# Rotations on GpSimd, and a re-ordered stage between attention and experts with accumulating transfers

### What is the reference?

```python
# x: (4, 1024, 512); 16 heads of 128; 64 experts, 8 of them for each token
def attn(x):                                    # x = layernorm(x)
    q = rmsnorm((x @ wq) heads) * q_norm_w      # before the rotation
    latent = x @ w_kv_down                      # (.., 128)
    v, k_rope, k_nope = latent @ wv, latent @ w_k_rope, latent @ w_k_nope
    q = concat(rope(q[..., :64]), q[..., 64:])
    k = rmsnorm(concat(rope(k_rope), k_nope)) * k_norm_w
    # rope: y1 = x1*cos + x2*sin, y2 = -x1*sin + x2*cos; half of the angles are 0
    p = softmax(causal(q @ k.T / sqrt(128)))
    return (p @ v) @ wo
def ffn(x):                                     # x = layernorm(x), 4096 tokens
    scores = sigmoid(x @ router.T); sc = scores + e_bias
    # best 4 of 8 groups by the sum of each group's two best; of those the best 8 experts
    w = scores[top8] / scores[top8].sum() * 2.5
    # a token's place in its expert is its rank by token; places from 256 on are dropped
    moe = sum_k w[k] * (silu(x @ w_gate[e]) * (x @ w_up[e])) @ w_down[e]
    return moe + (silu(x @ sh_gate) * (x @ sh_up)) @ sh_down
x = x + attn(layernorm(x));  x = x + ffn(layernorm(x))
```

### What was edited?

Three things are changed. The rotations move from VectorE to GpSimd, in four parts of two tiles, and the routing of a tile in the later groups of a batch starts a step earlier and sums later. In `route_last` TensorE's work is re-ordered: the logits, whose matmuls have 64 columns, alternate with sixths of a round of 512-column matmuls, the turns of four tiles come together, and from the second round on each quarter of the down product is followed by a sixth of a later round's gate and up product; ScalarE takes each part of a round as soon as it is made, VectorE chooses in another order and makes the second half's routing products itself. All eight rounds of the shared sum are added to the output in memory by accumulating transfers, after the last batch's own rows have been stored there; before, four rounds were, and four were added by VectorE to rows loaded or held and then stored. GpSimd issues all 64 table transfers in this stage, and the experts begin without any left.

```diff
...
@@ -514,11 +513,17 @@
+    def rotate_at(kind, n):
+
+        if kind.last:
+            return None
+        return {9: 0, 10: 1, 11: 2, 13: 3}.get(n) if kind.over else {7: 0, 9: 1, 11: 2, 13: 3}.get(n)
+
     Plan = namedtuple("Plan", "front normed turn logit choose slot prods sums entry")
...
-        return Plan(3, 5, 6, 8, 9, 12, 13, 14, 15) if kind.fresh else Plan(0, 2, 3, 5, 7, 10, 11, 12, 13)
+        return Plan(3, 5, 6, 8, 9, 12, 13, 14, 15) if kind.fresh else Plan(0, 2, 3, 5, 6, 10, 11, 14, 15)
@@ -666,9 +671,25 @@
+        def rotate(G, pair, opening=False):
+
+            u = PAIRS * G + pair
+            at = slice(2 * pair, 2 * pair + 2)
+            pool.wait_ge(S["qk_copied"], TILES * G + at.stop)
+            if not opening:
+                pool.wait_ge(S["rope_done"], 2 * u)
+            x = qk[:, at].rearrange("p t (w s) n -> p (t w) s n", s=PAIR)
+            x1, x2 = x[:, :, :, 0:ROT], x[:, :, :, HALF:HALF + ROT]
+            tab = [rope[:, k, at].rearrange("p t w n -> p (t w) n").unsqueeze(2).to_broadcast([P, 4, PAIR, ROT]) for k in range(4)]
+            for dst, src, k in ((prod[:, 0], x2, 1), (prod[:, 1], x1, 3), (x1, x1, 0), (x2, x2, 2)):
+                nc.gpsimd.tensor_tensor(dst, src, tab[k], ALU.mult).then_inc(S["rope_prod"], 1)
+            pool.wait_ge(S["rope_prod"], 4 * u + 4)
+            nc.gpsimd.tensor_tensor(x1, x1, prod[:, 0], ALU.add).then_inc(S["rope_done"], 1)
+            nc.gpsimd.tensor_tensor(x2, x2, prod[:, 1], ALU.subtract).then_inc(S["rope_done"], 1)
+
         def norm_qk(G, i):
             newton_qk(G, i)
-            pool.wait_ge(S["rope_done"], 2 * (NP * G + i) + 2)
+            pool.wait_ge(S["rope_done"], 2 * PAIRS * G + PARTS[i][1])
             pool.wait_ge(S["rn_made"], NP * G + i + 1)
@@ -711,21 +732,21 @@
                     products(R)
+                if rotate_at(kind, n) is not None:
+                    rotate(G + 1, rotate_at(kind, n))
                 if rms_at(kind, n) is not None:
...
         for i in range(NP):
+            for pair in range(PARTS[i][0] // 2, PARTS[i][1] // 2):
+                rotate(0, pair, opening=pair == 0)
             norm_qk(0, i)
...
         low_values(G, 2 * PAIRS - 1)
-        pool.wait_ge(S["entries_made"], 3 * ((BATCH - 1) * GROUPS + 1))
-        for j in range(TOPK):
-            scatter(j)
-        pool.wait_ge(S["scattered"], 16 * TOPK * ((BATCH - 1) * GROUPS + 1))
@@ -892,22 +913,6 @@
             nc.vector.tensor_reduce(ss[:, t, :], sq[:], AX.X, ALU.add).then_inc(S["sq_summed"], 1)
-
-        def rotate(G, i, opening=False):
-
-            at = slice(*PARTS[i])
-            n = 2 * (at.stop - at.start)
-            dve.wait_ge(S["qk_copied"], TILES * G + at.stop)
-            if not (opening and i == 0):
-                dve.wait_ge(S["rope_done"], 2 * (NP * G + i))
-            x = qk[:, at].rearrange("p t (w s) n -> p (t w) s n", s=PAIR)
-            x1, x2 = x[:, :, :, 0:ROT], x[:, :, :, HALF:HALF + ROT]
-            tab = [rope[:, k, at].rearrange("p t w n -> p (t w) n").unsqueeze(2).to_broadcast([P, n, PAIR, ROT]) for k in range(4)]
-            for dst, src, k in ((prod[:, 0, 0:n], x2, 1), (prod[:, 1, 0:n], x1, 3), (x1, x1, 0), (x2, x2, 2)):
-                nc.vector.tensor_tensor(dst, src, tab[k], ALU.mult).then_inc(S["rope_prod"], 1)
-            dve.wait_ge(S["rope_prod"], 4 * (NP * G + i) + 4)
-            nc.vector.tensor_tensor(x1, x1, prod[:, 0, 0:n], ALU.add).then_inc(S["rope_done"], 1)
-            nc.vector.tensor_tensor(x2, x2, prod[:, 1, 0:n], ALU.subtract).then_inc(S["rope_done"], 1)
@@ -1144,8 +1149,6 @@
                     rms(G + 1, rms_at(kind, n))
-                if n and rms_at(kind, n - 1) is not None:
-                    rotate(G + 1, rms_at(kind, n - 1))
                 between(n, 4)
...
@@ -1577,29 +1574,15 @@
-        def load_base(j):
-            if j > ADDED:
-                sp.wait_ge(base_out, 16 * (j - ADDED))
-            sp.dma_start(based[:], rows_of(m["sum_rows"], j)).then_inc(base_in, 16)
-
-        def store_base(j):
-            sp.wait_ge(S["base_made"], j - ADDED + 1)
-            sp.dma_start(rows_of(m["sum_rows"], j), rest(j)[:]).then_inc(base_out, 16)
-
         load_xs(1)
+        for q in quads:
+            sp.dma_start(rows_of(m["sum_rows"], FIRST + q), acc[:, q * QUAD:(q + 1) * QUAD]).then_inc(own_out, 16)
         for q in quads:
...
             sp.dma_start(rows_of(m["xn_rows"], FIRST + q), xn[:, q]).then_inc(S["xn_out"], 16)
-        load_xs(2)
-        load_base(ADDED)
-        for j in range(3, FIRST):
+        for j in range(2, FIRST):
             load_xs(j)
-        for j in range(ADDED, LAST):
-            store_base(j)
-            if j + 1 < FIRST:
-                load_base(j + 1)
         sp.wait_ge(S["xn_out"], 16 * QUADS)
-        sp.wait_ge(base_out, 16 * (LAST - ADDED))
@@ -1615,28 +1598,37 @@
             pool.wait_ge(S["down_copied"], QUAD * (j + 1))
+            if own(j) is not None:
+                pool.wait_ge(own_out, 16 * QUADS)
             nc.gpsimd.dma_start(rows_of(m["sum_rows"], j), downs[j % 2][:], accum_op=ALU.add).then_inc(added[j % 2], 16)
-        def table(i):
-            scatter_choice(m, i, sem("table_part"))
-
+        def table(first, last):
+            for i in range(first, last):
+                scatter_choice(m, i, sem("table_part"))
+
+        pool.wait_ge(sem("entries_made"), 3 * ((BATCH - 1) * GROUPS + 1))
+        for j in range(TOPK):
+            nc.gpsimd.indirect_dma_start(
+                m["slot_table"], bass.IndirectOffsetOnAxis(m["trow"][:, j:j + 1], 0), m["tentry"][:, j, :], None,
+                bounds_check=SLOTS - 1, oob_is_err=False).then_inc(sem("scattered"), 16)
+        products(0)
         add_down(0)
-        products(0)
+        pool.wait_ge(S["entries_made"], 3)
+        table(0, 4)
         add_down(1)
-        pool.wait_ge(S["entries_made"], 3)
-        for i in range(EARLY // 3):
-            table(i)
+        table(4, 12)
         add_down(2)
-        products(1)
+        table(12, 24)
         add_down(3)
-        for i in range(EARLY // 3, 2 * EARLY // 3):
-            table(i)
+        table(24, CHOICES // 2)
+        add_down(4)
         pool.wait_ge(S["entries_made"], 6)
-        for i in range(2 * EARLY // 3, EARLY):
-            table(i)
-        pool.wait_ge(sem("table_part"), 16 * EARLY)
-        for k in range(2):
-            pool.wait_ge(added[k], 16 * (ADDED // 2))
+        table(CHOICES // 2, CHOICES // 2 + 8)
+        add_down(5)
+        table(CHOICES // 2 + 8, CHOICES // 2 + 20)
+        add_down(6)
+        table(CHOICES // 2 + 20, CHOICES)
+        add_down(7)
...
@@ -1815,46 +1820,36 @@
-        def base(j):
-            dve.wait_ge(S["down_copied"], QUAD * (j + 1))
-            if own(j) is None:
-                dve.wait_ge(base_in, 16 * (j - ADDED + 1))
-            nc.vector.tensor_tensor(rest(j)[:], downs[j % 2][:], rest(j)[:], ALU.add).then_inc(S["base_made"], 1)
-
         means(0)
...
         means(1)
+        normed(1)
+        low_rows(1)
         inner_low(0)
-        normed(1)
+        choose(0)
+        ranked(0)
+        slot_rows(0)
+        onehots(0)
         inner(1)
-        low_rows(1)
         inner_low(1)
-        choose(0)
+        choose(1)
+        entries(0)
         inner(2)
-        slot_rows(0)
         inner_low(2)
-        onehots(0)
-        choose(1)
+        ranked(1)
+        slot_rows(1)
+        onehots(1)
         inner(3)
         inner_low(3)
-        entries(0)
-        slot_rows(1)
-        onehots(1)
+        products(1)
         inner(4)
...
         entries(1)
-        inner(5)
-        inner_low(5)
-        inner(6)
-        inner_low(6)
-        base(4)
-        inner(7)
-        inner_low(7)
-        base(5)
-        base(6)
-        base(7)
+        for j in range(5, LAST):
+            inner(j)
+            inner_low(j)
...
@@ -1891,19 +1886,22 @@
-        def gated(j):
+        def gated(j, u):
+
+            part = u // 2
+            if u == 0 and own(j) is None:
+                pe.wait_ge(xs_in[j % 2], 16 * (j // 2 + 1))
+            elif u == 0:
+                pe.wait_ge(S["low"], QUAD * (own(j) + 1))
+            dst, at = ((psX[0][:], slice(0, P)), (psX[1][:], slice(P, 2 * P)), (bank[0], slice(2 * P, GU)))[part]
+            if j and u % 2 == 0:
+                pe.wait_ge(S["set_copied"], 4 * (j - 1) + (1, 2, 4)[part])
             if own(j) is None:
-                pe.wait_ge(xs_in[j % 2], 16 * (j // 2 + 1))
-            else:
-                pe.wait_ge(S["low"], QUAD * (own(j) + 1))
-            for part, (dst, at) in enumerate(((psX[0][:], slice(0, P)), (psX[1][:], slice(P, 2 * P)), (bank[0], slice(2 * P, GU)))):
-                if j:
-                    pe.wait_ge(S["set_copied"], 4 * (j - 1) + (1, 3, 4)[part])
-                if own(j) is None:
-                    dst = dst.rearrange("p (t n) -> p t n", n=P)
-                for c in range(CHUNKS):
```

(148 more changed lines are left out.)

9 lines of the change are left out of this document (2 added, 7 removed).

### What did one profiled run look like?

One profiled execution on the slowest core, in us unless ns is written; L12 is line 12 of the kernel. 1 busy time (PEld: TensorE's weight loads), 2 busy tenths in 40 slices (PEclk: granted clock), 3 DMA queues, 4 the chain that ended last, 5 costly groups with the idle time before them and its releaser, 6 DMA issues. The chain is left out here.

```text
span 3672.4 us, 71507 instructions
## 1 busy us (share of the span) xinstructions
PE 3175.4 (86%) x20864; PEld 2762.3 (75%) x20864; DVE 2550.9 (69%) x5934; ACT 1747.5 (48%) x4075; POOL 1589.8 (43%) x2921
## 2 busy tenths in 40 slices
PE   3499999898888887888888888999888975999997
PEld 1388888788777886788888778888877754787776
DVE  2476777767777776777777867777876445777775
ACT  2255555555455444454444445555453322555554
POOL 0132332334444443444444434444443165776775
PEclk7699999999998998999999899999999786999999
DMA  8401100121111111211111112111112435999997
GB/s 277 164 23 38 40 26 26 61 74 52 38 52 38 38 61 35 88 39 38 39 45 38 61 36 87 38 51 37 37 37 75 160 58 170 238 238 237 236 242 160
DMA packets 186382, 323.86 MB, mean 88 GB/s; under 512 B 27360, under 2 KB 105056, under 8 KB 176848
## 3 DMA queue, kind: packets, MB, share of 16 engines
q1 hardware_dynamic: 132208, 231.37, 18.4%
q0 software_dynamic: 39232, 71.53, 10.5%
q10 hardware_dynamic: 14752, 18.88, 1.5%
HBM read 229.38 MB, written 92.41 MB: 88 GB/s over the span
## 5 line engine op out<-in xcount | busy, mean ns | idle before, releaser
L681 POOL TENSOR_TENSOR attnT<-scaled,attnT 128x256 fp32r<-128x256 f32 x256 | 187.8, 739 | 900.8 <-ACT attnT L768 900.8
L1270 PE MATMUL bank<-ident,probs 128*128 128x128 f32 x2304 | 370.7, 292 | 134.5 <-DVE pT L958 133.8
L781 ACT ACTIVATE pT<-bank 128x512 fp32r<-128x512 f32 (+3 forms) x768 | 354.1, 498 | 177.7 <-PE bank L1270 171.7
L958 DVE TENSOR_TENSOR pT<-bank,pT 128x512 fp32r<-128x512 f32 (+3 forms) x768 | 400.7, 549 | 47.5 <-ACT pT L781 46.9
L755 ACT ACTIVATE probs<-psS,nmax 128x128 f32<-128x128 f32 (+7 forms) x512 | 385.9, 754 | 72.6 <-DVE nmax L940 72.1
L940 DVE TENSOR_REDUCE nmax<-psS 128x1 f32<-128x128 f32 (+7 forms) x512 | 384.2, 750 | 38.0 <-PE psS L1255 24.7
L1270 PEld LDWEIGHTS bank<-ident,probs 128*128 128x128 f32 x2304 | 283.0, 149 | 154.6 <-DVE pT L958 138.4
L98 PE MATMUL bank<-pT,lat 128*128 128x256 f32 (+1 forms) x1280 | 384.4, 300 | 0.0
L99 PE MATMUL bank<-pT,lat 128*128 128x256 f32 (+1 forms) x1280 | 373.9, 292 | 0.0
L100 PE MATMUL bank<-pT,lat 128*128 128x256 f32 (+1 forms) x1280 | 371.4, 290 | 0.0
L736 ACT ACTIVATE sq<-bank 128x512 f32<-128x512 f32 x256 | 153.2, 598 | 439.6 <-PE bank L100 432.6
(11 more groups left out here) (355 smaller groups left out, 9743.1 us busy)
## 6 DMA issues: line engine op xcount, KB each, us to landing
wqk<-wqk_split SPq DMA_DIRECT2D x32, 1280.0 KB, 5.5
wvo<-wvo_split SPq DMA_DIRECT2D x32, 1024.0 KB, 4.9
gu_raw<-in_w_gate SPq DMA_DIRECT2D x64, 352.0 KB, 4.7
gu_raw<-in_w_up SPq DMA_DIRECT2D x64, 352.0 KB, 6.6
dn_raw<-in_w_down SPq DMA_DIRECT2D x64, 256.0 KB, 3.8
xT_rows<-xrT SPq DMA_DIRECT2D x24, 512.0 KB, 2.6
xs<-xT_rows SPq DMA_DIRECT2D x6, 2048.0 KB, 10.2
wqk_split<-part ACTq DMA_DIRECT2D x10, 1024.0 KB, 7.8
```

What stands on the lines that cost most here:

```text
L681: nc.gpsimd.tensor_tensor(attnT[:, 1, h, at], scaled[u % 2][:], attnT[:, 0, h, at].bitcast(F32), ALU.subtract).then_inc(S["attn_low"], 1)
L781: nc.scalar.activation(pT[u % 2][:, 0, 4 * c:4 * c + k, (n % 2) * P:(n % 2 + 1) * P], psT[c][:, 0:k * P].rearrange("p (j q) -> p j q", q=P ...
L958: nc.vector.tensor_tensor(pT[u % 2][:, 1][at], psT[c][:, 0:k * P].rearrange("p (j q) -> p j q", q=P), pT[u % 2][:, 0][at].bitcast(F32), AL ...
L1270: last = nc.tensor.transpose(psT[c][:, (j - 4 * c) * P:(j - 4 * c + 1) * P], probs[n % 4][:, j * P:(j + 1) * P], ident[:])
```

### How long did it take before?

| | |
|---|---|
| time before, median of 3 (lowest to highest) | 3679.1 us (3667.25 to 3704.71) |
| profiled execution: time, span | 3674.2 us, 3672.4 us |
| PE busy / PE weight load busy | 3175.4 us (86%) / 2762.3 us (75%) |
| DVE busy | 2550.9 us (69%) |
| ACT busy | 1747.5 us (48%) |
| POOL busy | 1589.8 us (43%) |
| mean granted TensorE clock | 0.924 |

### What happened to the run time?

The kernel now needs 3.0% less time.

The changed kernel took 3573.06 us (median of 4, 3570.29 to 3579.63), the kernel before, timed beside it, 3691.9 us (3667.25 to 3722.5). The ratio is 0.9702, 95% interval 0.9637 to 0.9768: faster by 3.0%. On the other runs' chips the kernel before took 3673 and 3676 us, so part of the 119 us between these medians is its own spread; the two profiles differ by 103.9 us.

The account below looks back on a forecast made before the run. TensorE was taken to bound attention, except in a stretch of each group where VectorE sets the pace. From 3679 us, 40 for attention and 45 for the stage between were subtracted, giving 3594; predicted 3595, between 3520 and 3680.

Parts of the forecast that it names:

- a gain from VectorE's relief in attention: Attention: 1 to 1.5 us a group left of the rotations' 5.6 us on VectorE, 40 us in all.
- one from the stage between: Between attention and experts: about 20 us from the tail and about 25 from the fuller clock, together 45 us.
- 131 us of waiting for VectorE's low parts of the probabilities: Attention: TensorE's wait for VectorE; at most these 131 us and the low clock behind it can come back.
- The fear for GpSimd: Crowded stretch of attention's groups: 24 rotation operations, 12 us a group, make GpSimd nearly full; norms and low values come late.
- the way to a slower kernel: Attention: norms and low values delayed 3 us a group net, adding 96 us, time 3730 us; slower by over 1%: 0.11.
- 20 us less idle time behind TensorE's last matmul: Tail of the stage between, 32 us: earlier choices and tables sent inside the stage take about 20 us of it.
- a fuller clock: Stage between: TensorE's 169 busy us at clock 0.77 would be nearer 130 at full clock; about 25 us gained.
- accumulating transfers could keep the first wait: Stage between: ScalarE's 19.8 us wait for an accumulating transfer can stay, with more such transfers.

### Why was the prediction right?

The prediction was 3595 us, between 3520 and 3680, faster; measured were 3573 us. Its two claims, a gain from VectorE's relief in attention and one from the stage between, both held. Its sum came near partly by luck: the gain in attention was put too low and that of the stage too high, and the wait from which the first was reasoned was not the one that the rotations shortened.

**Main cause.** The kernel became faster because the rotations left VectorE in the groups of attention that also route a tile to its experts (the routed groups). With the rotations alone moved to GpSimd and all else as before, the time was 3604.4 us (ratio 0.9834, 0.9744 to 0.9924), and attention ended 77.6 us earlier in its profile; the full change has 77.2. Steady routed groups of the second and third batches went from 84.8 to 81.0 us; unrouted ones, in which VectorE had room, stayed at 71.6. The new stage between attention and experts adds the rest: alone it gave a ratio of 0.9932 (0.9910 to 0.9953), 25 us, and 26.2 us in its profile. The profiles of the kernel before and the changed one are 103.9 us apart.

**The gain in attention was mis-sized: 40 us forecast, 77 in the profiles.** The prediction let 1 to 1.5 us a group remain of the 5.6 us that the rotations took on VectorE; they had taken 5.8 (185.1 us over 32 groups). Routed groups of the second and third batches kept 4.0, those of the fourth 1.5, and unrouted ones 0.2. The gain belonged to routed groups and the passages between batches, and by an estimate from matmul counts and busy times about half of it came by the clock: from 900 to 2700 us it rose from 0.93 to 0.95 with the rotations moved alone.

**The wait behind that gain was another.** The prediction reasoned from TensorE's 131 us of waiting for VectorE's low parts of the probabilities. With the rotations alone 121 us of that wait were left. Gone was the wait for the slot rows of the routing, 39.2 us (1.4 were left), since VectorE made these rows directly behind a part of the rotation. In the changed kernel the wait for the low parts is 54.5 us, but that is the work of the routing's new steps, and other waits grew in its place.

**The fear for GpSimd was right, in size up to 136 us.** The prediction said that 24 operations of 0.5 us, 12 us a group, would nearly fill GpSimd. They take 0.46 us, and in the 25 us of a routed group in which VectorE is busiest GpSimd is now busy 20.5, before 17.8. It gave as the way to a slower kernel that norms and low values would come late by 3 us a group. Without any rotation the changed kernel takes 3436.7 us, 136 us less, with routed groups of 74.4 to 76.1 us, and TensorE's wait for the scaled values is 7.1 us instead of 60.0. But with the rotations moved alone and the routing at its old steps, that wait was 14.3 us (8.7 before), so it takes the new steps as well to make it long. Since the kernel gained, the rotations had cost more on VectorE than they now cost on GpSimd. Four buffers in place of two for the scaled values took ScalarE's wait for GpSimd away and gave no time (3582.7 us): TensorE then waited for GpSimd directly. That a routed group is now limited by GpSimd's chain of rotation, reciprocal root, norm and low values fits these runs, but a share by way of VectorE, which is busy 37 us less without the rotations, was not ruled out.

**The rival that was not named.** The new steps of the routing, alone and with the rotations still on VectorE, gave a ratio of 0.9833 (0.9761 to 0.9906) and let attention end 39 us earlier. With the rotations moved as well, attention ended no earlier than with the rotations alone (77.2 and 77.6 us), and single profiles of the same attention differ by 3 and 9 us. By the measured times the full change (0.9702, 0.9637 to 0.9768) lies 0.7% under the product 0.9767 of the other two parts; that the steps earned this is neither shown nor excluded by the intervals. So the steps were not needed for the gain as far as the profiles show, and a part of it could have been had by them instead.

**The gain of the stage was mis-sized: 45 us forecast, 28 in the profiles, 25 when run alone.** The prediction expected 20 us less idle time behind TensorE's last matmul. It grew from 30 to 38 us: the last table transfers had been sent in the experts' block, beside that block's clearing and first loads, and now the block begins after them, so its preparation stands alone in front of the read of the table. TensorE's own part shrank by 37 us, more than the 25 forecast for a fuller clock: 20 us of it are busy time, at a clock of 0.91 instead of 0.77, and 17 idle time. Its cause was not the alternation of narrow and wide matmuls: without it the part took 156 us instead of 166 at the same clock, and the kernel 3561.7 us; the alternation brought a wait of 13.4 us for VectorE with it. By the traces it was two waits: 19.3 us for a sum that stood behind 16 table transfers in GpSimd's order, and 10.2 us at the start, of which 2.5 are left, with the low clock that followed such pauses. The prediction held that accumulating transfers could keep the first wait; they did not, since each is now issued before or between short runs of the table's. That the second goes with the stage's edit is shown by the kernel with that edit alone (2.5 us); the first, and how much the accumulating sums in place of VectorE's additions gave by themselves, is read from the traces and not tested one by one.

**A neighbour effect.** Some of VectorE's operations are longer or shorter by what GpSimd does beside them: with the rotations moved, the one-hot operation of the routing, which in the timeline had run beside GpSimd's norms and now does not, fell from 1.46 to 0.69 us, and another of 64 columns, which now runs beside a rotation, grew from 0.22 to 1.15 us. "GPSIMD Engine Reference" in the Trainium skill (section Specifications) says that GpSimd shares its SBUF interfaces with VectorE and contends with VectorE instructions that have two SBUF inputs or use a two-port mode. The trace agrees for these two operations, which have two SBUF inputs. In sum it was no second gain: VectorE as a whole lost 177 us, and the rotations had been 185.

### What carries over to other kernels?

Moving work from the limiting engine pays only in the stretches where that engine limits: here 4.0 us a group where routing crowded it and 0.2 where it did not. Remove the work altogether in a test to see what it costs where it now stands. Two changes that relieve one crowd need not add, so try each alone before crediting either, and look at which wait each one takes away: it may not be the longest. When some operations of an engine get shorter, look at its total too, since others may have grown. On an engine that issues transfers in order, put the transfer that frees a buffer ahead of long runs of small ones. Before moving work ahead of the end of a block, look at what else ran beside that work: here the next block's preparation had been hidden by it.

### What did the runs show of the hardware?

A VectorE comparison of 512 float32 columns with both inputs in SBUF took 1.46 us when it ran beside GpSimd's tensor operations and 0.69 us when it did not, and an addition of 64 columns 0.59 against 0.23 us (means, with single ones of 0.21 us beside GpSimd's norms). Another operation of 64 columns, `equal`, took 0.22 us, and 1.15 us where GpSimd's rotation ran beside it. VectorE's subtractions into `pT`, which read PSUM, had a mean of 0.549 us before and 0.548 us after, though GpSimd was busy 299 us more. A rotation step of 128 columns took 0.29 to 0.31 us on VectorE (means of the four kinds) and 0.46 us on GpSimd. "GPSIMD Engine Reference" (its introduction) in the Trainium skill calls VectorE roughly twice as fast for elementwise work; at this size the trace has about 1.5 times. A chain of dependent 8-column operations on GpSimd advanced by one about every 0.38 us, of which 0.20 were busy. An indirect transfer of a column of table entries took GpSimd 1.28 us, 0.98 of them busy, so 16 in a row held it for 21 us.
